# First attention of a six-block decoder kernel: tanh and the first correction kept in PSUM, three sets of banks for the scores by key, two weight tiles fewer split ahead of the loop

## The chip, the cores and the metric

The kernel runs on the 8 cores of one Trainium2 chip, in one launch. The cores do not exchange data. The metric is the device time in microseconds of the slowest core. The profile of an execution gives each core's span (first to last instruction) and the TensorE clock that it was granted, as a share of full speed.

Engines: PE is TensorE (PEld its weight load), DVE is VectorE, ACT is ScalarE, POOL is GpSimd, SP issues most DMAs.

## The reference, cut to what matters

A decoder of two layers works on x of shape (4, 256, 256): attention with rotary embedding, a quantised linear block, a mixture of experts (16 routed and 2 shared), a second attention, a cross attention, a second mixture (64 routed, 2 shared). Only the first attention is touched:

```python
q = (x @ wq).reshape(B, S, H, D)          # B=4, S=256, H=16, D=16, after a layer norm of x
k = (x @ wk).reshape(B, S, H, D)
v = (x @ wv).reshape(B, S, H, D)
q = apply_rope(q)
k = apply_rope(k)
scores = jnp.einsum('bqhd,bkhd->bhqk', q, k) / math.sqrt(D)
scores = scores + causal[None, None, :, :]
attn = jax.nn.softmax(scores, axis=-1)
out = jnp.einsum('bhqk,bkhd->bqhd', attn, v).reshape(B, S, E)
return out @ wo
```

## The kernel before, in words

Each core takes one batch entry (two cores share one) and computes the first attention for all 256 queries and all 16 heads. Heads go in 8 pairs (`PAIRS`). The work is laid out engine by engine: each stage appends a function to a list for each engine, and the engines meet only at semaphores, so the order on each engine is the order in which its instructions are written.

The first attention (function `attention`, with `rope` true) goes in two passes.

*By query.* `by_query(j)` (L605) has PE compute the scores of pair j with the queries on the partitions; DVE takes the negated row maxima (`maxima`, L907). After each four pairs `split_maxima(g)` (L886 a cast, L888 a subtraction of 16 elements a row) prepares them, PE turns them (`turn_maxima`, L625), and ACT copies them out (`copy_maxima`, L800).

*By key.* `by_key(j)` (L629 to L652: matmuls of L644, L647 and L649, eight in all) computes the scores of pair j again with the keys on the partitions, and subtracts the maxima in the same accumulation. 768 values a partition lie in two PSUM banks, banks 4 and 5 for even j and 2 and 3 for odd j (`bk_banks`). The exponential of a pair is then made from a table value and a correction, because the table's exp alone is not exact enough:

- ACT: tanh of half the scores into `PR[:, j % 4]` in SBUF (L811), then exp of the scores into `TH[:, j % 2]` in SBUF (L814).
- POOL: f = 0.5 exp + 0.5 in place in `TH` (`half_plus_one`, L757).
- DVE (`exponential`): w = (w - 1) f (L895), w = (w + 2) f (L897), both in place in `PR`.
- POOL: 2 w - 1 in place in `PR` (L765), which gives the probabilities.
- PE: `values(j)` (L669, 12 matmuls of 64 columns) multiplies them with V into banks 6 and 7.

PE's order in the loop over j is: by query of the last pair (j = 0); `turn_maxima(1)` and four filler matmuls of 512 columns (j = 2; `keep_clock`, L330: products of a tile of zeros that nobody reads); a share of the next block's work (`aside`: at j = 3 four transposes of a weight, L970, at j = 7 two more, L974); `by_key(j + 1)`; from j = 3 on (`LAG`) `values(j - 3)`. The last three `values` come behind the loop, the last two with four fillers ahead of each. DVE does all eight `maxima` and both `split_maxima` and then the eight `exponential`, and reads the turned weights of the next block (`aw_dve`, L982) last. Then DVE divides (L944, L946), PE projects (L457), DVE adds the residual (L958).

Semaphores around the loop: `s_s2` scores by key ready, `s_near` exp written, `s_th` tanh written, `s_f` f written, `s_b` second correction written, `s_e` probabilities written, `s_av` values done. `by_key(j)` waits for `s_near.at(j - 1)`, that is until ACT has read the scores of pair j - 2.

*Weight tiles.* The mixtures multiply in two parts, a high and a low one. Every tile of weights (128 by 768) is loaded by SP and split by POOL: a rounding copy (`high_weights`, L194) and a subtraction (`low_weights`, L204). `BEFORE` = 5 tiles are split ahead of POOL's part in the attention, 9 more (up to `HELD` = 14) right behind it, while the quantised block runs on the other engines. SP holds back the load of tiles t and t + 1 until tile t - 5 is split.

*The quantised block* (`quantised`) follows the attention: a layer norm, then two linear maps with rounding, for the most part small operations of DVE in a chain, among them L1056 (rounding) and L1061 (clipping) on 128x256 and 128x512 values in SBUF. The first mixture, bound by PE, follows it.

## Time and profile before

| what | us |
|---|---|
| median of 3 runs | 271.16 (270.13 to 272.45) |
| the profiled execution | 269.4 |
| its span on the slowest core (core 4) | 267.6 |
| spans of the eight cores | 258.3 to 267.6 |
| DVE busy on core 4 | 176.9 (66%) |
| PE busy on core 4 | 228.7 (85%) |
| POOL busy on core 4 | 135.2 (51%) |

The profiled execution's own time is 1.8 us above its span: what lies ahead of the first and behind the last instruction. The profile page shows core 4. On that core the first attention runs from the start to about 70.7 us, the quantised block to 102.8, the first mixture to 163, the rest to the end. A line such as L895 is the line of the kernel.

### The profile page before, as it was taken

The page shows a single profiled execution, that of the slowest core. Times are in us where ns is not written, and L with a number is a line of the kernel's source. Part 1 is how long each engine was busy: PE and PEld are TensorE (multiplying, and loading weights), DVE is VectorE, ACT ScalarE, POOL GpSimd, SP SyncE. Part 2 cuts the span into 40 slices and gives each one's busy share as a digit, 9 for nine tenths or more (in the row PEclk, how much of TensorE's full clock was granted, in tenths as well). Part 3 has the DMA queues.
Part 4 walks back from the last instruction along what each step waited for, and adds up shares of the span by engine and source line. Part 5 has one row for each costly group of instructions (what it writes and reads, how often), then busy time and mean ns, then how long its engine had stood idle before and what let it go on. Part 6 is the DMA issues. An engine that isn't in the chain of part 4 may idle for free.

```text
span 267.6 us, 3616 instructions; the slowest of 8 cores (258.3 to 267.6 us)
## 1 busy us (share of the span) xinstructions
PE 228.7 (85%) x1278; PEld 174.7 (65%) x1287; DVE 176.9 (66%) x368; ACT 108.3 (40%) x212; POOL 135.2 (51%) x113
## 2 busy tenths in 40 slices
PE   4799799969859697998999994898997898888885
PEld 1368688857415243997999992656983587666674
DVE  1395868884577456066665679447864666999993
ACT  2355174510201732424234235166623536666641
POOL 9208958878999002028899999200000004665520
PEclk9988678877857887578888888599999999999999
DMA  6983420000495300002433445400000000878600
GB/s 142 288 276 119 133 103 0 2 0 1 133 305 193 118 0 0 2 0 79 156 120 119 120 133 210 129 0 0 2 2 0 0 2 3 238 237 237 225 4 21
DMA packets 10589, 25.78 MB, mean 96 GB/s; under 512 B 1593, under 2 KB 2763, under 8 KB 10443
## 3 DMA queue, kind: packets, MB, share of 16 engines
q1 hardware_dynamic: 9867, 23.35, 27.8%
q10 hardware_dynamic: 704, 2.20, 3.0%
q8 instruction: 10, 0.16, 0.2%
q14 instruction: 8, 0.07, 0.1%
HBM read 25.42 MB, written 0.13 MB: 95 GB/s over the span
## 4 chain that ended last, share of the span: by engine, by line
PE 54%; DVE 24%; issue 7%; ACT 7%; DMA 4%; POOL 3%; SPq 0%; ACTq 0%; DVEq 0%
PE PS L226 8%; PE PS L227 7%; PE PS L229 7%; PE PS L330 6%; PE PS L457 5%; PE PS L669 5%; DMA WA<-in_w 4%; DVE m_hidden L1599 3%; ACT W_high L196 3%; DVE temp L341 2%; PE PS L597 2%; PE PS L618 2%; DVE PR L895 2%; POOL TT L757 2%; DVE Y L373 2%
## 5 line engine op out<-in xcount | busy, mean ns | idle before, releaser
L204 POOL TENSOR_TENSOR W_low<-W,W_high 128x768 fp32r<-128x768 f32 x43 | 79.4, 1847 | 70.3 <-ACT W_high L196 67.6
L330 PE MATMUL PS<-filler 128*128 128x512 bf16 x140 | 46.9, 458 | 17.3 <-DVE rstd L343 6.2
L194 POOL TENSOR_SCALAR W_high<-W 128x768 fp32r<-128x768 f32 x32 | 26.7, 834 | 25.6 <-PE PS L229 13.3
L330 PEld LDWEIGHTS PS<-filler 128*128 128x128 bf16 x149 | 14.7, 111 | 37.7 <-DVE rstd L343 9.6
L669 PE MATMUL PS<-V,PR 128*128 128x64 f32 x160 | 22.6, 295 | 2.0 <-POOL PR L765 2.0
L669 PEld LDWEIGHTS PS<-V,PR 128*128 128x128 f32 x160 | 22.2, 216 | 2.8 <-POOL PR L765 2.2
L226 PE MATMUL PS<-m_YT_high,W_high 128*128 128x256 f32 x72 | 22.7, 331 | 1.1 <-DVE PS L1325 1.1
L1325 DVE SCALAR_TENSOR_TENSOR PS<-PS,BI,m_A 128x256 f32<-128x256 f32 x18 | 8.9, 492 | 19.9 <-ACT m_A L1307 19.9
L227 PE MATMUL PS<-m_YT_high,W_low 128*128 128x256 f32 x72 | 21.6, 317 | 0.0
L226 PE MATMUL PS<-W_high,m_YT_high 128*128 128x512 f32 x36 | 15.2, 421 | 4.8 <-issue 3.8
L907 DVE TENSOR_REDUCE nm<-PS 128x2 f32<-128x512 f32 (+1 forms) x24 | 13.5, 596 | 7.2 <-PE PS L618 7.1
L204 DVE TENSOR_TENSOR W_low<-W,W_high 128x768 fp32r<-128x768 f32 x11 | 17.2, 1562 | 1.5 <-ACT W_high L196 1.0
L226 PEld LDWEIGHTS PS<-m_YT_high,W_high 128*128 128x128 f32 x72 | 16.8, 234 | 1.8 <-POOL W_low L204 1.3
L196 ACT ACTIVATE W_high<-W 128x768 fp32r<-128x768 f32 x22 | 17.3, 836 | 0.0
L227 PEld LDWEIGHTS PS<-m_YT_high,W_low 128*128 128x128 f32 x72 | 16.8, 234 | 0.1
L229 PE MATMUL PS<-m_YT_low,W_high 128*128 128x256 f32 x72 | 16.5, 317 | 0.0
L1307 ACT ACTIVATE m_A<-PS,BI 128x256 f32<-128x256 f32 x18 | 8.5, 474 | 17.8 <-PE PS L229 17.8
L1558 ACT ACTIVATE m_hidden_high<-PS 128x256 fp32r<-128x256 f32 x18 | 6.9, 385 | 21.0 <-PE PS L1532 21.0
L1344 DVE SCALAR_TENSOR_TENSOR X<-PS,m_comb,X 128x256 f32<-128x256 f32 x32 | 13.9, 476 | 0.4 <-PE PS L229 0.4
L227 PE MATMUL PS<-W_high,m_YT_low 128*128 128x512 f32 x36 | 14.1, 393 | 0.0
L229 PEld LDWEIGHTS PS<-m_YT_low,W_high 128*128 128x128 f32 x72 | 13.5, 233 | 0.0
L1599 DVE TENSOR_TENSOR m_hidden<-m_hidden,m_comb 128x256 f32<-128x256 f32 x16 | 12.8, 798 | 0.6
(229 smaller groups left out, 549.1 us busy)
## 6 DMA issues: line engine op xcount, KB each, us to landing
W<-in_moe_w SPq DMA_DIRECT2D x27, 768.0 KB, 4.4
WA<-in_w ACTq DMA_DIRECT2D x1, 1024.0 KB, 8.8
WA<-in_w SPq DMA_DIRECT2D x1, 512.0 KB, 9.9
WA<-in_w ACTq DMA_DIRECT2D x1, 512.0 KB, 11.2
R<-in_rows SPq DMA_DIRECT2D x1, 512.0 KB
PR<-in_masks_in ACTq DMA_DIRECT2D x1, 384.0 KB, 6.2
X<-in_x SPq DMA_DIRECT2D x1, 256.0 KB, 5.0
GU<-in_fside SPq DMA_DIRECT2D x1, 256.0 KB, 10.2
```

Of the source, the lines that this page charges most:

```text
L194: eng.tensor_scalar(hi, raw, 1.0, 0.0, ALU.mult, ALU.add).then_inc(s_whp, 1)
L196: eng.activation(hi, raw, ACT.Copy).then_inc(s_wha, 1)
L204: eng.tensor_tensor(WL[:, tile % HELD, :], W[:, tile % RAW, :], WH[:, tile % HELD, :].bitcast(F32), ALU.subtract).then_inc(s_wld if by_dve ...
L226: pe.matmul(dst, l_hi, r_hi, start=start and k == 0, stop=False, skip_group_check=True)
L227: pe.matmul(dst, l_lo, r_hi, start=False, stop=False, skip_group_check=True)
L229: mm = pe.matmul(dst, l_hi, r_lo, start=False, stop=stop and k == n - 1, skip_group_check=True)
L330: pe.matmul(PS[:, bank, :], filler[:, 0:P], filler[:], start=True, stop=True, skip_group_check=True)
L457: mm = pe.matmul(dst, lhs(k), rhs(k), start=start and k == 0, stop=stop and k == KT - 1, skip_group_check=True)
L669: mm = pe.matmul(PS[:, 6 + qt, c], pr[:, p0:p0 + P], values_of[:, kt, c], start=kt == 0, stop=kt == 1 or (rope and qt == 0), skip_group_ch ...
L907: dve.tensor_reduce(nm[:, qt, 2 * j:2 * j + 2], z, AX.X, ALU.max, negate=True).then_inc(s_max.sem, 1)
L1344: dve.scalar_tensor_tensor(X[:, t, :], PS[:, 4 + e % 2, D * t:D * t + D], comb[:, t, e - SH0:e - SH0 + 1], X[:, t, :], ALU.mult, ALU.add). ...
L1599: dve.tensor_tensor(by_expert, by_expert, comb[:, 0, e:e + 2 * TB].unsqueeze(2).to_broadcast([P, 2 * TB, F1]), ALU.mult).then_inc(s_hw, 1)
```

## The change

Five edits, all of them in the first attention:

1. ACT takes exp first (into `TH`, as before) and tanh second, and writes tanh in place into the scores' PSUM banks. It waits for its own exp (`s_near`) between the two.
2. DVE's first correction is in place in PSUM; the second reads PSUM and writes `PR` in SBUF. The wait for `values(j - 4)`, which ACT had ahead of tanh, stands ahead of that second correction.
3. The scores by key have three sets of banks, 4 and 5, 2 and 3, 0 and 1, in turn. `by_key(j)` waits for the second correction of pair j - 3 (`s_b.at(j - 2)`); the first three wait for maxima only.
4. On PE `turn_maxima(1)` goes to bank 6 and is issued at j = 1 behind `by_key(2)`, without the four fillers; all six transposes of the next block's weights are issued at j = 7, behind `values(4)`; two fillers of 128 columns (`keep_clock_narrow`) follow `values` at j = 3 to 6; the fillers behind the loop wait for `s_b` and not for `s_near`.
5. `BEFORE` is 3: three tiles are split ahead of POOL's part in the attention, and eleven behind it.

```diff
--- before.py
+++ after.py
@@ -52,7 +52,7 @@
 RAW = 6
 HELD = 14
 AFTER = 7
-BEFORE = 5
+BEFORE = 3
 LATE = T0 + HELD
 LEAD = 2
 INV_ROOT = 1.0 / DH ** 0.5
@@ -329,6 +329,11 @@
             for _ in range(n):
                 pe.matmul(PS[:, bank, :], filler[:, 0:P], filler[:], start=True, stop=True, skip_group_check=True)
 
+        def keep_clock_narrow(pe, bank, n):
+            for _ in range(n):
+                pe.matmul(PS[:, bank, 3 * P:4 * P], filler[:, 0:P], filler[:, 0:P], start=True, stop=True,
+                          skip_group_check=True)
+
         def keep_clock_beside(pe, bank, chain_steps, counts):
 
             for count in counts:
@@ -539,7 +544,7 @@
 
             def bk_banks(j):
 
-                return 2 if j % 2 else 4
+                return 4 - 2 * (j % 3)
 
             def by_query_probs(j):
                 return PR[:, j % 2, 0:2 * S]
@@ -556,6 +561,9 @@
 
 
             KW = 2 * (S + P)
+
+            def by_key_scores(j):
+                return PS[:, bk_banks(j):bk_banks(j) + 2, :].rearrange("p b c -> p (b c)")[:, 0:KW]
 
             @stages["pe"].append
             def _(pe):
@@ -622,7 +630,7 @@
                 def turn_maxima(g):
                     pe.wait_ge(*s_nl.at(g + 1))
                     for qt in range(QTILES):
-                        mm = pe.transpose(PS[0:2 * GROUP, 4 - 4 * g, P * qt:P * qt + P],
+                        mm = pe.transpose(PS[0:2 * GROUP, 4 + 2 * g, P * qt:P * qt + P],
                                           nmr[g][:, qt, :, :].rearrange("p a h -> p (a h)").bitcast(F32), ident)
                     mm.then_inc(s_nt.sem, 1)
 
@@ -630,10 +638,10 @@
                     g = j // (PAIRS // 2)
                     pe.wait_ge(*s_nc.at(g + 1))
 
-                    if j >= 2:
-                        pe.wait_ge(*s_near.at(j - 1))
-                    elif j == 1:
-                        pe.wait_ge(*s_max.at(QTILES * (PAIRS - 2)))
+                    if j >= 3:
+                        pe.wait_ge(*s_b.at(j - 2))
+                    elif j:
+                        pe.wait_ge(*s_max.at(QTILES * (PAIRS - 3 + j)))
                     scores = PS[:, bk_banks(j):bk_banks(j) + 2, :].rearrange("p b c -> p (b c)")
                     c = 0
                     for ka, kb, qa, qb in by_key_pieces:
@@ -704,18 +712,23 @@
                     for j in range(PAIRS):
                         if j == 0:
                             by_query(PAIRS - 1)
-                        if j == 2:
-                            turn_maxima(1)
-                            keep_clock(pe, 1, 4)
-                        aside["pe"](pe, j)
                         if j + 1 < PAIRS:
                             by_key(j + 1)
+                        if j == 1:
+                            turn_maxima(1)
+                        if j == LAG:
+                            pe.wait_ge(*s_nc.at(2))
                         if j >= LAG:
                             values(j - LAG)
+                        if j == PAIRS - 1:
+                            pe.wait_ge(*s_b.at(PAIRS - 2))
+                            aside["pe"](pe, j)
+                        elif j >= LAG:
+                            keep_clock_narrow(pe, 7, 2)
                     for j in range(PAIRS - LAG, PAIRS):
                         if j > PAIRS - LAG:
 
-                            pe.wait_ge(*s_near.at(PAIRS))
+                            pe.wait_ge(*s_b.at(PAIRS - 1))
                             keep_clock(pe, 4, 4)
                         values(j)
                 else:
@@ -797,7 +810,7 @@
                 def copy_maxima(g):
                     act.wait_ge(*s_nt.at(g + 1))
                     n_q = P * QTILES
-                    act.activation(nmT[g][0:2 * GROUP, 0:n_q], PS[0:2 * GROUP, 4 - 4 * g, 0:n_q], ACT.Copy).then_inc(s_nc.sem, 1)
+                    act.activation(nmT[g][0:2 * GROUP, 0:n_q], PS[0:2 * GROUP, 4 + 2 * g, 0:n_q], ACT.Copy).then_inc(s_nc.sem, 1)
 
                 for j in range(PAIRS):
                     if rope:
@@ -805,13 +818,12 @@
                             copy_maxima(j // 2)
 
                         act.wait_ge(*s_s2.at(j + 1))
-                        z = PS[:, bk_banks(j):bk_banks(j) + 2, :].rearrange("p b c -> p (b c)")[:, 0:KW]
-                        if j >= BUFS:
-                            act.wait_ge(*s_av.at(j - BUFS + 1))
-                        act.activation(PR[:, j % BUFS, 0:KW], z, ACT.Tanh, scale=0.5 * INV_ROOT).then_inc(s_th.sem, 1)
+                        z = by_key_scores(j)
                         if j >= 2:
                             act.wait_ge(*s_b.at(j - 1))
                         act.activation(TH[:, j % 2, :], z, ACT.Exp, scale=INV_ROOT).then_inc(s_near.sem, 1)
+                        act.wait_ge(*s_near.at(j + 1))
+                        act.activation(z, z, ACT.Tanh, scale=0.5 * INV_ROOT).then_inc(s_th.sem, 1)
                     else:
                         act.wait_ge(*s_nb.at(j + 1))
                         if j >= 2:
@@ -889,12 +901,14 @@
 
                 def exponential(j):
 
-                    w, f = PR[:, j % BUFS, :], TH[:, j % 2, :]
+                    u, f = by_key_scores(j), TH[:, j % 2, :]
                     dve.wait_ge(*s_f.at(j + 1))
                     dve.wait_ge(*s_th.at(j + 1))
-                    dve.scalar_tensor_tensor(w, w, 1.0, f, ALU.subtract, ALU.mult).then_inc(s_u.sem, 1)
+                    dve.scalar_tensor_tensor(u, u, 1.0, f, ALU.subtract, ALU.mult).then_inc(s_u.sem, 1)
                     dve.wait_ge(*s_u.at(j + 1))
-                    dve.scalar_tensor_tensor(w, w, 2.0, f, ALU.add, ALU.mult).then_inc(s_b.sem, 1)
+                    if j >= BUFS:
+                        dve.wait_ge(*s_av.at(j - BUFS + 1))
+                    dve.scalar_tensor_tensor(PR[:, j % BUFS, :], u, 2.0, f, ALU.add, ALU.mult).then_inc(s_b.sem, 1)
 
                 def maxima(j):
                     dve.wait_ge(*s_s1.at(j + 1))
@@ -962,14 +976,13 @@
         s_wt = sem("q_weights_transposed")
 
         def aw_pe(pe, j):
-            if j == 3:
+            if j == PAIRS - 1:
                 pe.wait_ge(s_q, 32)
                 for kt in range(KT):
                     for t in range(2):
                         c = 2 * P * kt + P * t
                         mm = pe.transpose(PS[:, 1, c:c + P], GU[:, t, P * kt:P * kt + P], ident)
                 mm.then_inc(s_wt, 1)
-            if j == PAIRS - 1:
                 for t in range(2):
                     mm = pe.transpose(PS[:, 0, P * t:P * t + P], DN[:, t, :], ident)
                 mm.then_inc(s_wt, 1)
```

## Rows read from the trace of the kernel before

**Rows 1.** Cores: span and mean granted TensorE clock.

```profile
core 4: 267.6 us, clock 0.852
core 5: 265.7 us, clock 0.855
```

**Rows 2.** Chain that ended last, core 4: start us, us, what.

```profile
46.05 1.58 DVE PR L895
...
52.20 1.58 DVE PR L895
```

**Rows 3.** Timeline of DVE, core 4: start us, us, engine, line, operation, [idle before <-releaser].

```profile
37.23 0.95 DVE L895 SCALAR_TENSOR_TENSOR PR<-PR,TT 128x768 f32<-128x768 f32 x1
...
47.66 1.46 DVE L897 SCALAR_TENSOR_TENSOR PR<-PR,TT 128x768 f32<-128x768 f32 x1
```

**Rows 4.** Timeline of POOL, core 4.

```profile
46.78 1.53 POOL L757 TENSOR_SCALAR TT<-TT 128x768 f32<-128x768 f32 x1
```

**Rows 5.** Timeline of ACT, core 4.

```profile
49.15 0.81 ACT L814 ACTIVATE TT<-PS 128x768 f32<-128x768 f32 x1 [1.33 <-DVE PR L897]
```

**Rows 6.** Timeline of PE, core 4.

```profile
37.58 0.44 PE L625 MATMUL PS<-C,nmr 128*16 128x128 f32 x2
...
50.10 0.53 PE L644 MATMUL PS<-nmT,head_r 128*128 128x256 f32 x2 [0.43 <-ACT TT L814]
...
51.35 1.71 PE L669 MATMUL PS<-V,PR 128*128 128x64 f32 x12
52.88 0.44 PE L974 MATMUL PS<-C,DN 128*128 128x128 f32 x2
...
56.88 2.26 PE L669 MATMUL PS<-V,PR 128*128 128x64 f32 x12 [2.02 <-POOL PR L765]
...
62.41 1.23 PE L330 MATMUL PS<-filler 128*128 128x512 bf16 x4
63.45 1.71 PE L669 MATMUL PS<-V,PR 128*128 128x64 f32 x12
```

**Rows 7.** Groups by line, DVE, 108 to 164 us, core 4: busy us, mean ns.

```profile
L1325 DVE SCALAR_TENSOR_TENSOR PS<-PS,BI,m_A 128x256 f32<-128x256 f32 x18 | 8.9, 492 | 19.9 <-ACT m_A L1307 19.9
```

**Rows 8.** Timeline of all engines in the first mixture, core 4.

```profile
122.17 1.83 POOL L204 TENSOR_TENSOR W_low<-W,W_high 128x768 fp32r<-128x768 f32 x1
...
122.55 0.49 DVE L1325 SCALAR_TENSOR_TENSOR PS<-PS,BI,m_A 128x256 f32<-128x256 f32 x1
```

**Rows 9.** Timeline of DVE, core 4, between the passes.

```profile
29.26 0.75 DVE L888 TENSOR_TENSOR nmr<-nm,nmr 128x16 fp32r<-128x16 f32 x1
```

**Rows 10.** Timeline of DVE, core 3.

```profile
38.39 1.57 DVE L895 SCALAR_TENSOR_TENSOR PR<-PR,TT 128x768 f32<-128x768 f32 x1 [2.52 <-POOL TT L757]
```

**Rows 11.** Timeline of POOL behind the attention, core 4.

```profile
62.86 0.83 POOL L194 TENSOR_SCALAR W_high<-W 128x768 fp32r<-128x768 f32 x1
...
85.32 1.81 POOL L204 TENSOR_TENSOR W_low<-W,W_high 128x768 fp32r<-128x768 f32 x1
```

**Rows 12.** Timeline of DVE in the quantised block, core 4.

```profile
85.51 2.03 DVE L1056 TENSOR_SCALAR q_R<-q_XS,q_rs 128x256 f32<-128x256 f32 x2
87.57 0.76 DVE L1061 TENSOR_SCALAR q_R<-q_R 128x512 f32<-128x512 f32 x2
```

**Rows 13.** The same on core 5.

```profile
87.14 0.62 DVE L1056 TENSOR_SCALAR q_R<-q_XS,q_rs 128x256 f32<-128x256 f32 x2
```

**Rows 14.** Busy us by stretch, core 3: PE, PEld, DVE, ACT, POOL, then granted clock, DMA.

```profile
46.00:56.00 10.00, 10.00 (x47) 9.52 (x46) 8.34 (x7) 3.48 (x5) 5.69 (x6) 0.50 0.01 2
```

**Rows 15.** Timeline of PE, core 3: two successive starts of by_key.

```profile
41.94 0.77 PE L644 MATMUL PS<-nmT,head_r 128*128 128x256 f32 x2 [3.31 <-ACT TT L814]
...
46.36 0.77 PE L644 MATMUL PS<-nmT,head_r 128*128 128x256 f32 x2
```

**Rows 16.** Timeline of PE, core 2.

```profile
49.59 0.59 PE L644 MATMUL PS<-nmT,head_r 128*128 128x256 f32 x2 [1.26 <-ACT TT L814]
```

**Rows 17.** Timeline of PE, core 0.

```profile
49.23 0.47 PE L644 MATMUL PS<-nmT,head_r 128*128 128x256 f32 x2 [1.25 <-ACT TT L814]
```

## The prediction

> **What bounds the kernel now.** First the spans of the cores. Core 4 ends last with 267.6 us, core 5 follows with 265.7 [rows 1]; both have a mean granted clock of about 0.85, and a gain counts only where it arrives on them. The working below is for core 4, and then for core 5.
>
> Next the chain of waits, from which the reader sees what the loop by key costs. The first correction of a pair starts at 46.05 and that of the pair after the next at 52.20 [rows 2]: 6.15 us for two pairs, 3.07 for one. The timeline of DVE tells why. The same correction takes 0.95 us at 37.23, while the second of 47.66 takes 1.46 [rows 3] and the first of 46.05 takes 1.58 [rows 2]. POOL's operation on 768 values takes 0.83 alone (the same kind on a weight tile, [rows 11]), and 1.53 at 46.78 [rows 4], when DVE was at work since 46.05. DVE ends at 47.62, POOL 0.7 later at 48.31, DVE's next 0.8 later at 49.12. So the two do not overlap: each waits for the other to end. Two corrections at about 0.8 and two POOL operations at about 0.7 make the 3.07 of a pair. Both of DVE's tensor operands lie in SBUF there.
>
> Third the timeline of PE, because the cover matters: `by_key` takes 51.35 - 50.10 = 1.25 us and `values` 52.88 - 51.35 = 1.53 [rows 6], 2.78 of the 3.07. PE idles only 0.43 ahead of one `by_key` in two, and 2.02 ahead of `values(5)` [rows 6]. So DVE and POOL bound the loop, but PE is right behind them.
>
> **The change part by part.**
>
> *Corrections through PSUM.* The mixture has DVE's instruction of this form with PSUM, one SBUF operand and PSUM out: 492 ns for 256 elements, the mean of 18 [rows 7], and 0.49 also at 122.55, inside POOL's 1.83 us of 122.17, which is not longer than its 1.81 elsewhere [rows 8, 11]. With one operand in PSUM they run side by side. For 768 elements I add 512 at about 1.05 ns each: 0.49 + 0.54 = 1.03. The ends are 0.95, the SBUF form alone [rows 3], and 1.58, the SBUF form held up [rows 2]; I take 1.03, because row 7 is the same form. A pair then costs DVE 2 x 1.03 + 0.04 = 2.1 us in place of 3.07, and POOL 2 x 0.83 = 1.7.
>
> The Trainium skill, "VectorE: DVE Perf Modes", section Rules for kernel authors, says to accept the slow rate on a matmul's output or to copy it to SBUF first if many operations follow; that speaks against this edit. Its section on the TRN2 errata prices a PSUM source 62 cycles above an SBUF source, an estimate of 16 x 0.065 = 1.0 us more of DVE over the loop. By it the end does not move, because PE bounds the loop; by the rows the SBUF form costs up to 1.58.
>
> *ACT.* Exp is 0.81 [rows 5]; I take the same for tanh into PSUM, which no row shows (ends: half and double). With the wait between them 0.81 + 0.07 + 0.81 = 1.7 a pair, with double 2.5: below PE's 2.8, so hidden. If it were not, f would still come early, since exp is first now.
>
> *Three sets of banks, and PE's order.* `by_key(j)` waits for the second correction of pair j - 3. At the start this is dearer than before. `turn_maxima(1)` runs at 37.58 to 38.02 [rows 6]; the first correction starts at 37.23 [rows 3], pair 0 is through at 39.3 and pair 1 at 41.4. So PE idles 1.3 us, runs `by_key(3)` 1.25, idles 0.85, and starts `by_key(4)` at 41.45. The four fillers that stood here are gone. From there PE has no wait: `by_key`, `values` and two fillers of 128 columns, which I put at 0.15 (a quarter of 62.41 to 63.45 for four of 512, [rows 6], with something for the switch): 2.93 a pair, four times = 11.7. Behind `values(4)` 1.53 come the six transposes, 0.8 (before: 0.27 for the two of 52.88 and about 0.53 for four), `values(5)` 1.53, fillers 1.04, `values(6)` 1.53, fillers 1.04, `values(7)` 1.71. Sum: 41.45 + 11.7 + 9.2 = 62.35. Before it ended at 63.45 + 1.71 = 65.16 [rows 6]. That is -2.8 us. DVE is not late: scores of pair 7 at 51.5, f at 53.3, corrections through at 55.4, probabilities at 56.3, and `values(7)` starts at 60.6. Nor is the wait for `values(j - 4)`: values(3) ends about 53.1, ahead of the last second correction at 54.4.
>
> *Five tiles to three ahead.* On core 4 POOL still held DVE's 16-element subtraction to 0.75 us at 29.26 [rows 9], where 0.17 would do; with three tiles it has just ended: -0.6, and all behind it moves. On core 3 the first correction waits 2.52 for POOL [rows 10], which had its tiles first; there more is saved. SP's loads of tiles 8 and 9 wait for the split of tile 3, so they go behind the attention; one splits in 2.70 us ((87.13 - 62.86) / 9, [rows 11]) and tile 8 is reached some 13 us after the first, so nobody waits for a load.
>
> *The price of that.* Eleven tiles of 2.70 take 29.7 behind the attention, in place of 24.3. The split begins 1.95 behind the last correction (62.86 against 60.9: 52.20 + 6.15 and 2.55 for the two). Now 55.4 - 0.6 + 1.95 = 56.75, and ends at 86.4; before at 87.13. But the quantised block starts 3.4 earlier, so by its own time POOL goes on 2.7 us longer. That covers L1061, clear before at 87.57 with 0.76 [rows 12]. What cover costs shows in L1056: 2.03 held up on core 4 [rows 12], 0.62 free on core 5 [rows 13], 1.41. I charge +1.4 for L1061 on core 4 (ends: 0 and 3.6, two waits of 1.8).
>
> **Sum.** Core 4: -2.8 - 0.6 + 1.4 = -2.0, span 265.6. Core 5: its first correction is likewise held by POOL's tiles (about -0.9 there), -2.8 for the loop, and both L1056 and L1061 and the small one ahead of them get covered, +1.4 + 1.4 + 0.7: -0.2, span 265.5. So both end at 265.6. The execution goes from 269.4 (1.8 above its span) to 267.4, -0.7%; against the median of 271.16, which is 1.8 above that execution, I forecast 271.2 - 2.0 = 269.2.
>
> **The rivals.**
>
> *A. PE's clock falls in the new gap: slower.* On core 3 the clock was 0.50 for all of 46 to 56, with PE busy throughout [rows 14], and stayed there: `by_key` to `by_key` 46.36 - 41.94 = 4.42 a pair [rows 15], after a wait of 3.31. Core 2 waits 1.26 and its clock falls, its two matmuls taking 0.59 [rows 16]; core 0 waits 1.25 and they take 0.47, it stays up [rows 17]. So such a wait can do it and need not. The change has waits of 1.3 and 0.85 with only 1.25 of work between them, and no fillers there. If the clock falls at 41, the loop costs 4 x (4.65 - 2.93) = 6.9 more and the tail some 5.4 (each `values` 2.4 for 1.53, fillers 1.7 for 1.04): +12.3 against the forecast, less the 3 of POOL that then falls clear of the quantised block: 269.2 + 9.3 = 278.5. If the small fillers help it back after half the loop, 273. I name 275. It decides as soon as either of cores 4 and 5 falls. Against it: PE is dense before and after the gap, and the small fillers follow.
>
> *B. The clock holds where it fell before: faster by more.* `values(5)` takes 2.26 after the wait of 2.02 and 1.71 later [rows 6]: the tail ran partly at the low clock, on core 3 the whole loop. A steady PE avoids that everywhere; if in most executions a core that had fallen early ends last, the gain is PE's 4.42 to about 2.5 a pair, and even half of it, 4 us, less 1 of cover, with -2.0: 266.
>
> *C. DVE and POOL still hold each other up, or PSUM is dear:* 1.58 a correction, 3.2 a pair. Then 37.23 + 8 x 3.2 + 0.85 + 1.71 = 65.4, nothing gained in the loop, -0.6 at the start, +1.4 behind: 272. Rows 8 speak against it.
>
> **How the numbers follow.** A measurement of this kernel tells about 1% from no change, 2.7 us. Chances: the forecast 0.42, its own range 267.5 to 270.5, of which 0.15 lies beyond -1% (a cover that costs nothing gives 267.8); A 0.24, nearly all slower; B 0.25, faster; C 0.09, mostly same. Faster 0.15 + 0.25 = 0.40; slower 0.21 of A and 0.04 of C = 0.25; same 0.35. The range reaches from 265.0 (B with a little more) to 275.5 (A's middle), leaving 0.1 of A and less than 0.1 of B outside.
>
> **What would show it.** L895 and L897 at about 1.03 each, the same whether POOL runs or not; L757 and L765 at 0.83; on core 4 `by_key` at steps of 2.9 us from about 41 without a wait; `values(7)` ending at 61.7; POOL's split ending at 86 and L1061 at about 2.2. Wrong if a correction takes over 1.4, if the steps of `by_key` are 4.4 or more, or if the quantised block on core 4 grows by more than 3.

## The result, and the profile after

The changed kernel is faster. Against the kernel before on the same chip the ratio is 0.9666, with a 95% interval of 0.9582 to 0.9751; on the median of 271.16 us that is 262.1 us, 2.9 below the lower end of the predicted range. The medians of all executions are 265.12 us (259.60 to 267.37) for the changed kernel and 269.81 (267.54 to 272.45) for the one before, a ratio of 0.983; the ratio of 0.9666 counts only executions in which no die is behind the other at a lower clock and which lie within 1.5% of the fastest, and of the changed kernel's nine these are two, of 259.60 and 261.81 us. So the direction is certain and the size is not: 262.1 us by the one, 266.4 by the other. The profiled execution took 264.47 us after and 269.4 before.

The spans of the cores of the changed kernel:

```profile
core 3: 260.5 us, clock 0.933
core 4: 261.0 us, clock 0.920
core 5: 253.6 us, clock 0.960
core 6: 262.7 us, clock 0.909
```

Cores 4 and 5, on which the forecast was worked out [rows 1], have 0.92 and 0.96 now, and core 6 ends last. All eight cores run the same program, so the stages can be compared as means over them, in the one profiled execution of each kernel. Each boundary is the start or end of a named instruction in the timelines (first of the first corrections, last of the second corrections, last `values`, last residual of the attention, last instruction of the quantised block, last of the first mixture, end of the span).

| us, mean of 8 cores | before | after | difference |
|---|---|---|---|
| start to first correction | 38.6 | 37.2 | -1.4 |
| first correction to end of `values` | 30.4 | 23.0 | -7.4 |
| end of `values` to end of attention | 5.3 | 4.9 | -0.4 |
| quantised block | 31.0 | 36.1 | +5.1 |
| first mixture | 53.3 | 52.5 | -0.8 |
| rest | 105.0 | 105.2 | +0.2 |
| span (slowest core) | 263.6 (267.6) | 258.8 (262.7) | -4.8 (-4.9) |

So the loop gave 7.4 us, and the quantised block took 5.1 back. The first line, -1.4, is not to be leaned on: the changed kernel profiled a second time has 35.6 there, 1.6 less than the 37.2 of the table. The timeline of DVE on core 4 shows the first part; it answers to [rows 3]:

```profile
36.87 0.96 DVE L907 SCALAR_TENSOR_TENSOR PS<-PS,TT 128x768 f32<-128x768 f32 x1
37.86 0.96 DVE L911 SCALAR_TENSOR_TENSOR PR<-PS,TT 128x768 f32<-128x768 f32 x1
```

The groups of the profile's page, which shows core 6, give the same for the eight first corrections and for POOL, which took 1.53 at this place before [rows 4]:

```profile
L770 POOL TENSOR_SCALAR TT<-TT 128x768 f32<-128x768 f32 x8 | 6.7, 834 | 14.0 <-ACT TT L824 13.8
L907 DVE SCALAR_TENSOR_TENSOR PS<-PS,TT 128x768 f32<-128x768 f32 x8 | 7.7, 963 | 8.4 <-POOL TT L770 8.4
```

A mean of 963 ns over all eight leaves no room for one of 1.58 as in [rows 2]: in these corrections DVE and POOL no longer hold each other up. What bounds the loop then is PE. Its timeline on core 4 answers to [rows 6]:

```profile
38.97 0.47 PE L652 MATMUL PS<-nmT,head_r 128*128 128x256 f32 x2 [1.27 <-DVE PR L911]
...
40.83 0.47 PE L652 MATMUL PS<-nmT,head_r 128*128 128x256 f32 x2 [0.62 <-DVE PR L911]
...
43.29 0.48 PE L652 MATMUL PS<-nmT,head_r 128*128 128x256 f32 x2
...
45.76 0.48 PE L652 MATMUL PS<-nmT,head_r 128*128 128x256 f32 x2
...
57.02 1.45 PE L677 MATMUL PS<-V,PR 128*128 128x64 f32 x12
```

The reader sees the two waits at the start, 1.27 and 0.62, and then none: one `by_key` every 2.47 us (43.29 to 45.76). `values(7)` ends at 58.47.

The second part, the give-back, is in the same core's timeline of DVE in the quantised block, the answer to [rows 12]:

```profile
80.51 2.61 DVE L1069 TENSOR_SCALAR q_R<-q_XS,q_rs 128x256 f32<-128x256 f32 x2
83.15 2.32 DVE L1074 TENSOR_SCALAR q_R<-q_R 128x512 f32<-128x512 f32 x2
```

and in POOL's, the answer to [rows 11]:

```profile
55.19 0.83 POOL L194 TENSOR_SCALAR W_high<-W 128x768 fp32r<-128x768 f32 x1
...
83.05 1.80 POOL L204 TENSOR_TENSOR W_low<-W,W_high 128x768 fp32r<-128x768 f32 x1
```

POOL splits its eleven tiles from 55.19 to 84.85. The block lies at 63.5 to 99.8 on this core, so the tiles cover its first 21.4 us. Before, nine tiles covered its first 16.5 (70.7 to 87.13).

Core 6, which ends last, shows the third thing:

```profile
37.30 0.47 PE L652 MATMUL PS<-nmT,head_r 128*128 128x256 f32 x2 [1.26 <-DVE PR L911]
...
39.17 0.77 PE L652 MATMUL PS<-nmT,head_r 128*128 128x256 f32 x2 [0.63 <-DVE PR L911]
...
43.80 0.78 PE L652 MATMUL PS<-nmT,head_r 128*128 128x256 f32 x2
...
48.44 0.78 PE L652 MATMUL PS<-nmT,head_r 128*128 128x256 f32 x2
```

Its stretches (busy us of PE, PEld, DVE, ACT, POOL, then the granted clock) say why the same matmuls take 0.77 for 0.47:

```profile
36.00:39.00 3.00, 1.28 (x9) 0.99 (x8) 2.93 (x4) 2.36 (x4) 2.25 (x3) 0.99 0.01 3
39.00:47.00 8.00, 7.83 (x37) 7.48 (x37) 5.70 (x7) 4.12 (x6) 4.18 (x6) 0.50 0.00 0
47.00:56.00 9.00, 9.00 (x44) 8.62 (x45) 3.85 (x4) 2.96 (x4) 3.21 (x4) 0.50 0.01 2
56.00:69.00 13.00, 12.55 (x92) 10.28 (x92) 5.41 (x13) 2.61 (x4) 11.24 (x13) 1.00 0.21 62
```

Behind the two waits the clock fell to its lower level (0.50, 1.2 GHz) and stayed there for 17 us. PE was busy for all of that but some 0.2 us, and the step became 4.64 us. Core 1 fell at the same place and came back after 6.8 us; the other six did not fall. In the kernel before every core fell somewhere between its first correction and the end of `values`, for 3.4 to 30.7 us, 15.1 on average; after, 3.0.

### The profile page after: what moved, and what is told of

Read it like the earlier page. It is cut to its first block, busy times and chain, and to the rows that moved or that the text cites. A ratio compares the mean times of both kernels' runs of the same rounds, so it can differ in the third digit from the quotient of the medians.

```text
span 262.7 us, 3641 instructions; the slowest of 8 cores (253.6 to 262.7 us)
## 1 busy us (share of the span) xinstructions
PE 219.0 (83%) x1291; PEld 166.5 (63%) x1291; DVE 176.5 (67%) x368; ACT 109.0 (42%) x212; POOL 128.8 (49%) x113
## 4 chain that ended last, share of the span: by engine, by line
PE 54%; DVE 28%; issue 7%; ACT 6%; DMA 4%; DVEq 0%; ACTq 0%; SPq 0%
PE PS L677 8%; PE PS L226 7%; PE PS L227 6%; PE PS L229 6%; PE PS L330 5%; PE PS L462 4%; DMA W<-in_moe_w 3%; DVE Y L378 2%; DVE m_hidden L1612 2%; ACT W_high L196 2%; PE PS L626 2%; DVE rstd L348 2%; PE PS L652 2%; DVE st L366 1%; DMA X<-in_x 1%
## 5 line engine op out<-in xcount | busy, mean ns | idle before, releaser
L330 PE MATMUL PS<-filler 128*128 128x512 bf16 x145 | 45.2, 434 | 18.9 <-DVE rstd L348 8.1
L677 PEld LDWEIGHTS PS<-V,PR 128*128 128x128 f32 x160 | 23.6, 228 | 0.4
L677 PE MATMUL PS<-V,PR 128*128 128x64 f32 x160 | 23.8, 306 | 0.0
L226 PE MATMUL PS<-m_YT_high,W_high 128*128 128x256 f32 x72 | 19.3, 291 | 1.4 <-DVE PS L1338 1.4
L227 PE MATMUL PS<-m_YT_high,W_low 128*128 128x256 f32 x72 | 18.4, 278 | 0.0
L226 PEld LDWEIGHTS PS<-m_YT_high,W_high 128*128 128x128 f32 x72 | 13.5, 188 | 2.1 <-POOL W_low L204 1.9
L229 PE MATMUL PS<-m_YT_low,W_high 128*128 128x256 f32 x72 | 14.2, 278 | 0.0
L227 PEld LDWEIGHTS PS<-m_YT_high,W_low 128*128 128x128 f32 x72 | 13.5, 188 | 0.1
L770 POOL TENSOR_SCALAR TT<-TT 128x768 f32<-128x768 f32 x8 | 6.7, 834 | 14.0 <-ACT TT L824 13.8
L907 DVE SCALAR_TENSOR_TENSOR PS<-PS,TT 128x768 f32<-128x768 f32 x8 | 7.7, 963 | 8.4 <-POOL TT L770 8.4
```

The lines of the kernel that those rows point to most:

```text
L226: pe.matmul(dst, l_hi, r_hi, start=start and k == 0, stop=False, skip_group_check=True)
L227: pe.matmul(dst, l_lo, r_hi, start=False, stop=False, skip_group_check=True)
L229: mm = pe.matmul(dst, l_hi, r_lo, start=False, stop=stop and k == n - 1, skip_group_check=True)
L330: pe.matmul(PS[:, bank, :], filler[:, 0:P], filler[:], start=True, stop=True, skip_group_check=True)
L677: mm = pe.matmul(PS[:, 6 + qt, c], pr[:, p0:p0 + P], values_of[:, kt, c], start=kt == 0, stop=kt == 1 or (rope and qt == 0), skip_group_ch ...
```

## The experiments

The stage times of each are means over the eight cores of its profiled execution, times are medians with the lowest and highest. Three groups of kernels ran, each on one chip with the kernel before beside it: 273.58 us (271.89 to 274.50) for the first group, 272.79 (267.44 to 273.73) for the second, 273.27 (270.19 to 274.57) for the third. Where an interval is given, it is that of the ratio to this. The changed kernel itself ran beside the second group only; by its two ratios, 0.9666 and 0.9804, it would take 264.4 to 268.2 us on the chip of the first group. This is an estimate.

### First group: one part at a time

**Five tiles ahead again, all else changed.**

```
-BEFORE = 3
+BEFORE = 5
```

> The changed kernel with BEFORE back at 5 (5 tiles split ahead of POOL's part of the attention, 9 behind). Theory (the gain is the end of the hold-up between DVE and POOL; the two tiles are a trade): on cores whose first f waits for POOL the corrections start up to 2.5 us later, the split behind ends 5.4 us minus that delay earlier, so the quantised block shortens by 1 to 4 us; the whole within 1.5 us of the changed kernel, about 265. Rival (most of the gain came from the three tiles): attention later by 2.5 us or more on most cores and a time of 268 or more. Correction L907 stays at 0.97 under both.

Measured: 264.81 us (263.91 to 273.13). The quantised block took 31.8 in place of 36.1, first correction to end of `values` 23.5. On core 3 the operations behind POOL's last tile are free again:

```profile
72.60 2.78 DVE L378 TENSOR_SCALAR Y<-X,mv,rstd 128x256 f32<-128x256 f32 x2
...
83.58 0.17 DVE L1061 TENSOR_SCALAR q_sc<-q_sc 128x4 f32<-128x4 f32 x1
84.00 0.61 DVE L1069 TENSOR_SCALAR q_R<-q_XS,q_rs 128x256 f32<-128x256 f32 x2
84.65 0.76 DVE L1074 TENSOR_SCALAR q_R<-q_R 128x512 f32<-128x512 f32 x2
```

L378, ahead of it, still takes 2.78. The block is back to 0.8 above the 31.0 of the kernel before, so nearly all of its growth (4.3 of 5.1) belongs to the two tiles that the change moved. As expected, the time is not to be told from that of the changed kernel, and core 1 shows what the two tiles cost in front of the loop:

```profile
35.20 0.97 DVE L907 SCALAR_TENSOR_TENSOR PS<-PS,TT 128x768 f32<-128x768 f32 x1 [2.50 <-POOL TT L770]
...
37.31 0.77 PE L652 MATMUL PS<-nmT,head_r 128*128 128x256 f32 x2 [4.16 <-DVE PR L911]
```

On cores 1, 2, 4 and 7 POOL is still at its tiles when the first correction could start. It waits 2.50, PE then waits 4.1 to 4.2 ahead of `by_key(3)` in place of 1.26, and the clock fell on all four, and on core 0 too, for 6.8 to 10.2 us; in the changed kernel it fell on two cores. This tells what the edit of `BEFORE` does: in the nine profiles with three tiles ahead, 72 cores, no first correction waits for POOL; in the five with five tiles ahead 11 of 40 do (in the kernel before, cores 1 and 3 [rows 10]).

**The kernel before with three tiles ahead.**

```
-BEFORE = 5
+BEFORE = 3
```

> The kernel before with BEFORE 3 alone. Theory: the loop keeps its 3.07 us a pair; up to 2.5 us earlier start on cores 1 and 3, given back by 5.4 us more of POOL's tiles in the quantised block; within 1% of before. Rival: 262 to 266, as the whole change.

Measured: 275.38 us (270.29 to 279.96), 0.7% above the kernel before and not to be told from it. First correction at 36.0 (-2.6), first correction to end of `values` 29.9, quantised block 34.6 (+3.6). The +3.6 is what this part does in the new kernel too. Of the -2.6 only 0.6 is shown to be its work (two of eight cores no longer wait 2.5 for POOL); the mean start of the first correction differs by 1.6 between two executions of the changed kernel alone. The change's gain does not come from this part.

**Tanh and first correction back in SBUF.** The sets of banks, the order on PE and the three tiles stay as changed.

```
 # ACT
-act.activation(z, z, ACT.Tanh, ...)
+act.activation(PR[:, j % BUFS, 0:KW], z, ACT.Tanh, ...)
...
 # DVE
-u, f = by_key_scores(j), TH[:, j % 2, :]
+u, f = PR[:, j % BUFS, :], TH[:, j % 2, :]
```

(The wait on `values(j - BUFS)` goes from DVE to ACT with it, and ACT's wait for its own exp is gone. Exp stays ahead of tanh.)

> The changed kernel with tanh and both corrections back in PR in SBUF; the order on PE, the three sets of banks and the three tiles stay. Theory (port): corrections at 0.95 to 1.57 again, 3.07 us a pair, last correction 8 us later than in the changed kernel, attention 4 to 7 us longer; time 267 to 270. Rival (order and banks do it): pair 2.5 us, time 265 or less.

Measured: 275.01 us (274.81 to 275.84), where 267 to 270 was expected: in the time the whole gain is gone. DVE's timeline on core 2:

```profile
45.84 1.57 DVE L908 SCALAR_TENSOR_TENSOR PR<-PR,TT 128x768 f32<-128x768 f32 x1 [0.73 <-POOL TT L770]
47.45 1.46 DVE L910 SCALAR_TENSOR_TENSOR PR<-PR,TT 128x768 f32<-128x768 f32 x1
...
52.00 1.57 DVE L908 SCALAR_TENSOR_TENSOR PR<-PR,TT 128x768 f32<-128x768 f32 x1 [0.73 <-POOL TT L770]
53.60 1.46 DVE L910 SCALAR_TENSOR_TENSOR PR<-PR,TT 128x768 f32<-128x768 f32 x1
```

Two pairs take 52.00 - 45.84 = 6.16 us, the 6.15 of [rows 2], and first to last correction takes 23.6 in place of 17.7 (before: 24.0). With one SBUF operand 0.96, with two 1.57 beside the same POOL instructions: this is the cause of the shorter corrections, shown by undoing it alone. It is not the whole of the loop's gain. From the first correction to the end of `values` this kernel takes 27.0 us, the changed one 23.0 and the kernel before 30.4. So 4.0 of the 7.4 come back, and 3.4 stay with what was left in place: PE's order, the third set of banks, the fillers, and the clock, which was at its lower level for 8.5 us on the mean of the cores against 15.1 before. No run takes these apart. The time is that of the kernel before all the same, because the block still pays for its eleven tiles (36.2 for 31.0).

**Tiles 6 to 13 split later**, behind the layer norm of the first mixture, so that only three tiles follow the attention.

```
+MID = 6
...
-split_early(pool, range(BEFORE, HELD))
+split_early(pool, range(BEFORE, MID))
...
-split_early(pool, range(HELD, LATE - AFTER))
+split_early(pool, range(MID, LATE - AFTER))
```

> The changed kernel with only 3 tiles split between attention and first mixture (tiles 3 to 5), the other 8 moved behind the layer norm of the first mixture, ahead of that mixture's own. Theory (the quantised block grew from about 31 to 36 us because POOL's tiles hold DVE's small operations up): the block falls to 26 to 28 us, and the whole by 7 to 10 us against the changed kernel, to about 256. Rival (the block grew because its PE clock is low or for its own chain): block 34 to 36, time as the changed kernel or worse, and the mixture waits for tiles.

Measured: 260.87 us (260.14 to 271.78), where about 256 was expected. The quantised block takes 24.0 on every core, 12.1 less than in the changed kernel, 7.0 less than before and 2 less than expected. What follows the mixture takes 110.7 for 105.2, which was not expected. Part of that is the clock, which is shown further down; on the four cores at full clock it is 107.0 to 110.1, so some 3 us are not the clock.

### Second group: the clock, and the old kernel with late tiles

**The changed kernel again.**

> The changed kernel once more, unchanged, as the measure for the other runs on this chip. Both theories: faster than before by 2 to 4% of the time; quantised block 34 to 37 us; corrections 0.97.

Measured: 267.84 us (265.70 to 270.69), ratio 0.9804 (0.9703 to 0.9904), at the lower end of the 2 to 4% expected; whether it is 2% is not certain. The medians give 0.982, as the 0.983 of the first time. Four of eight cores fell in the gap: cores 0, 2 and 6 took 24.7 to 24.8 from the first correction to the end of `values`, core 7 took 29.4, the others 21.6. So the fall costs 3.1 or 7.8 us on the core it hits, and here core 7 was the one that ended last.

**The four wide fillers behind `turn_maxima(1)` put back.**

```
 turn_maxima(1)
+keep_clock(pe, 7, 4)
```

> The changed kernel with four fillers of 512 columns behind turn_maxima(1) again (into bank 7). Theory (in the changed kernel the clock falls in the gap ahead of by_key(3) and by_key(4) on some cores, two of eight in the profile, and costs such a core 3 to 8 us): no core falls to 0.50 between the first correction and the end of the loop, the longest attention shrinks from about 29.5 to 22 us (first correction to last values), median 0 to 2 us better. Rival (the fillers cost PE time, gap does no harm): 0 to 1 us worse, the same number of falls.

Measured: 268.50 us (263.55 to 270.59), ratio 0.9676 (0.9581 to 0.9771). No core fell: all eight took 21.5 to 21.6. Core 6, where they fill the first wait:

```profile
34.81 0.81 PE L330 MATMUL PS<-filler 128*128 128x512 bf16 x3
36.02 0.47 PE L652 MATMUL PS<-nmT,head_r 128*128 128x256 f32 x2 [0.39 <-DVE PR L912]
...
37.88 0.48 PE L652 MATMUL PS<-nmT,head_r 128*128 128x256 f32 x2 [0.62 <-DVE PR L912]
...
40.33 0.48 PE L652 MATMUL PS<-nmT,head_r 128*128 128x256 f32 x2
```

The wait of 1.26 becomes 0.39, the one of 0.62 stays, and the matmuls keep 0.48. In the stages it is clear; in the times it can't be told from the changed kernel (0.9676 against 0.9804, intervals that overlap; the median is 0.7 higher and not 0 to 2 lower, as expected).

**The narrow fillers taken out.**

```
-keep_clock_narrow(pe, 7, 2)
+pass
```

> The changed kernel without the two fillers of 128 columns behind values at j = 3 to 6. Theory (they cost PE 0.1 us a pair and are there to bring a fallen clock back): cores that fell stay at 0.50 for the whole loop, 4.4 us a pair, their attention 5 us longer than in the changed kernel; cores that did not fall gain 0.4 us. Rival: they do nothing, all within 0.5 us.

Measured: 268.10 us (266.61 to 278.31). The five cores that did not fall took 21.1 or 21.2, 0.4 less; on the three that fell (1, 3 and 7) the clock came back only among the last `values` with their wide fillers: 34.0, 35.7 and 34.1, with 27.3 to 30.7 us at the lower level. Core 3's stretches (columns as above):

```profile
40.00:48.00 8.00, 7.74 (x37) 7.44 (x38) 5.77 (x7) 4.69 (x6) 4.85 (x7) 0.55 0.01 2
48.00:56.00 8.00, 8.00 (x38) 7.62 (x38) 3.85 (x4) 2.39 (x4) 2.64 (x4) 0.50 0.00 0
56.00:64.00 8.00, 8.00 (x40) 8.00 (x40) 4.22 (x8) 0.95 (x2) 6.40 (x10) 0.50 0.00 1
```

From 48 to 64 us PE is busy all the time and stays at 0.50: the kernel before did the same [rows 14]. The two matmuls of 128 columns a pair cost 0.4 us over the whole loop and save 5 to 11 where the clock has fallen (24.7 to 29.5 with them), about twice the 5 expected. The block gives some 4 of that back: it takes 31.6 to 32.1 on the three late cores and 35.8 to 36.4 on the others, since POOL is through earlier by the block's own time.

**The kernel before with tiles 6 to 13 later** (the same diff of `MID`, on the old kernel).

> The kernel before with only tile 5 split between attention and first mixture, tiles 6 to 13 moved behind the mixture's layer norm. Theory (POOL's tiles hold DVE up in the quantised block of the kernel before too, its 31 us being 24 and 7 of hold-up): block 24 us, time 5 to 8 us less than before. Rival (only the changed kernel suffers): block 31, no gain.

Measured: 269.15 us (267.48 to 269.90), ratio 0.9844 (0.9729 to 0.9958): faster, though not surely by 2%, and by less than the 5 to 8 us expected. The quantised block takes 24.0, as with the changed loop, and the loop stays at 30.4; what follows the mixture takes 107.5 and 108.4 on the two cores at full clock there, some 3 us more than before, and more on the others. So the block's time hangs on where POOL's tiles lie and not on the loop.

### Third group: the parts put together

**Tiles later, and the wide fillers** (both diffs on the changed kernel).

> The changed kernel with both: four fillers behind turn_maxima(1), and tiles 6 to 13 split behind the mixture's layer norm. Theory (two separate losses of the changed kernel, the fallen clock in the gap and POOL's tiles over the quantised block): no fall in the loop, 21.6 us from the first correction to the last values on every core, block 24.0, what follows the mixture 3 us longer on cores without a lower clock; the slowest core some 10 us below the changed kernel: 256 to 259. Rival (the gains do not add, since one hides the other): 260 or more.

Measured: 259.35 us (256.06 to 266.78), ratio 0.9387 (0.9331 to 0.9444): 6.1% below the kernel before, and below the changed kernel too (0.9666 and 0.9804, whose intervals lie above this one). The loop takes 21.6 on all cores, the block 24.0, what follows the mixture 107.7. Here the block's DVE can be set side by side on core 3. The changed kernel:

```profile
64.55 1.42 DVE L372 TENSOR_SCALAR half<-mv 128x2 f32<-128x2 f32 x1
...
66.09 0.80 DVE L346 SCALAR_TENSOR_TENSOR temp<-rstd,half 128x1 f32<-128x1 f32 x2
66.92 1.73 DVE L348 SCALAR_TENSOR_TENSOR rstd<-temp,rstd 128x2 f32<-128x2 f32 x1
68.69 2.78 DVE L378 TENSOR_SCALAR Y<-X,mv,rstd 128x256 f32<-128x256 f32 x2
...
80.49 2.60 DVE L1069 TENSOR_SCALAR q_R<-q_XS,q_rs 128x256 f32<-128x256 f32 x2
```

POOL's instruction beside the first of these:

```profile
64.15 1.80 POOL L204 TENSOR_TENSOR W_low<-W,W_high 128x768 fp32r<-128x768 f32 x1
```

This kernel, with POOL through with its three tiles:

```profile
71.80 0.17 DVE L373 TENSOR_SCALAR half<-mv 128x2 f32<-128x2 f32 x1
...
72.33 0.35 DVE L347 SCALAR_TENSOR_TENSOR temp<-rstd,half 128x1 f32<-128x1 f32 x2
72.72 0.16 DVE L349 SCALAR_TENSOR_TENSOR rstd<-temp,rstd 128x2 f32<-128x2 f32 x1
72.91 0.74 DVE L379 TENSOR_SCALAR Y<-X,mv,rstd 128x256 f32<-128x256 f32 x2
...
79.64 0.62 DVE L1071 TENSOR_SCALAR q_R<-q_XS,q_rs 128x256 f32<-128x256 f32 x2
```

From L372 to the end of L378 the layer norm takes 6.9 us (64.55 to 71.47), and here 1.85 (71.80 to 73.65). An operation on two numbers a partition takes 1.42 instead of 0.17 when a POOL instruction of 1.8 is under way: L372 ends at 65.97, POOL's at 65.95. So it waits for that instruction's end. Not every operation does: the reduction of L1060 takes 1.22 beside POOL and 1.22 without it. The Trainium skill's page "SBUF — State Buffer", section Who interferes with whom, puts it as a lock that holds for the whole instruction, for DVE instructions with two SBUF inputs and for those in a two-port mode; the corrections (0.96 with one SBUF operand, 1.46 to 1.58 with two) and L378 (2.78 for 0.74) agree with it.

**Five tiles ahead, tiles 8 to 13 later, fillers.**

```
-BEFORE = 3
+BEFORE = 5
+MID = 8
+keep_clock(pe, 7, 4)
```

> As the run before, but 5 tiles ahead of the attention and tiles 5 to 7 behind it, so 3 in that place again. Theory: block 24, two tiles (5.4 us of POOL) less over what follows the mixture, which gets 1 us shorter; first correction up to 2.5 us later on cores where POOL is late: within 1.5 us of the run before. Rival (three tiles ahead are worth much): 3 us more.

Measured: 262.62 us (259.15 to 263.46), ratio 0.9554 (0.9456 to 0.9652). Loop 21.7, block 24.0, three tiles behind the attention as in the one above. That is 3.3 us above it, with intervals apart, where 1.5 at most was expected and 3 was the rival's number. The stages do not bear the rival out: the first correction starts at 36.9 for 37.4. What follows the mixture takes 110.3 for 107.7, and six of the eight cores had the 0.81 shown below; the two at full clock took 105.2 and 106.0. One core, number 7, waited 2.50 for POOL and its clock fell, in spite of the fillers, for 3.4 us.

**Three tiles ahead, tiles 8 to 13 later, fillers** (five tiles behind the attention).

> As the first of this call, but 5 tiles between attention and mixture (3 to 7) and tiles 8 to 13 behind. Theory: POOL goes on 5.4 us longer, over the layer norm at the head of the quantised block, whose five small operations it holds up: block 27 to 29, what follows the mixture 1 us shorter; 2 to 3 us worse than the first. Rival (tiles in the block cost nothing by themselves): block 24.

Measured: 260.01 us (258.23 to 272.77). Block 28.8, what follows the mixture 105.9, both as expected; no core fell.

**Five tiles ahead and fillers, nothing later** (nine tiles behind the attention).

> The changed kernel with the four fillers and BEFORE 5. Theory: no fall in the loop; block 31.8 for 36.2, first correction at most 2.5 us later; so about 2 to 4 us better than the changed kernel with the fillers alone, 263 to 266. Rival (the three tiles are part of the gain): 267 or more.

Measured: 266.27 us (263.93 to 268.54), just above the 263 to 266 expected. Block 31.5. Two cores fell in the loop against the expectation: core 5 for 10.2 us, after its first correction had waited 0.80 for POOL, and core 6 for 3.4. In the three profiles with these fillers and three tiles ahead none of 24 cores fell. Put together, the block takes 24.0 us with three tiles behind the attention, 28.8 with five, 31.5 to 31.8 with nine and 36 with eleven.

### What the rest of the spans hides

In several executions some cores have a granted clock of 0.81 over a long stretch, at another place each time. Core 4 of the kernel before had it from 15 to 175 us, but for stretches at 0.50; a stretch out of that:

```profile
90.00:100.00 10.00, 8.40 (x39) 4.03 (x39) 5.40 (x17) 5.18 (x10) 0.00 (x0) 0.81 0.12 47
```

In the run with late tiles of the first group cores 2 to 5 had it behind the mixture, as core 2 shows:

```profile
170.00:250.00 80.00, 72.64 (x381) 57.31 (x381) 59.93 (x117) 40.12 (x81) 20.48 (x11) 0.81 0.28 80
```

and core 1 of the same execution had not:

```profile
170.00:250.00 80.00, 68.93 (x407) 53.21 (x407) 62.00 (x123) 41.05 (x84) 21.35 (x11) 1.00 0.26 80
```

Where it lies over what follows the mixture, that stretch takes some 111 us for 105 (the experiment with five tiles ahead, core 1 against core 5: 110.7 and 104.9). That is more than the 4.8 of the whole change, and it falls on old and new kernels alike. So differences of 1 or 2% between medians of four or five executions decide little here; the stage times of cores at full clock decide more.

## Why the prediction was wrong, point by point

**The step that failed is the first one: the loop was sized on core 4, in an execution in which that core's PE ran at a reduced clock.** The clock of 0.85 of cores 4 and 5 [rows 1] was no property of these cores. In that one execution they ran at 0.81 from 15 to 175 us; after, they ran at 0.92 and 0.96, and in 21 further executions of the kernel before the core that ended last was any of 2 to 7. The durations of PE in [rows 6], from which the forecast made its 2.93 a pair and its tail of 9.2, are those of 0.81. On core 4 the forecast has 25.1 us from the first correction to the end of `values` (62.35 - 37.23) and the run has 21.6. Of the 3.5 between them 1.8 lie in the four steps of `by_key` (11.7 against 4 x 2.47), 1.4 in the tail (9.2 against 7.8), 0.3 ahead of `by_key(4)`. Before it was 27.9, so the gain there is 6.3 and not 2.8; over the eight cores it is 7.4. Core 4's mixture got 5.2 us shorter as well (60.5 to 55.3) with its clock, and not by the change.

- *Corrections through PSUM:* right in kind and nearly in size. 0.96 each against 1.03, POOL 0.83, ACT's tanh into PSUM 0.80. Undoing this alone brings 1.57 back, and 4.0 of the loop's 7.4. The 62 cycles that the Trainium skill, "VectorE: DVE Perf Modes", in its section on the TRN2 errata, puts on a PSUM source do not show: 0.96 from PSUM, 0.95 from SBUF [rows 3].
- *Waits ahead of the fourth and fifth `by_key`:* 1.27 and 0.62 against 1.3 and 0.85. Steps of 2.47 against 2.93: the term that was mis-sized (`values` 1.71 in [rows 6], 1.45 here).
- *Five tiles to three ahead:* the mechanism is right, and so is the -0.6 as a mean: two cores in eight waited 2.5 for POOL and now none does. But it was worked out from the small subtraction of core 4 [rows 9], and on that core the start moved by 0.36 (37.23 to 36.87).
- *The price of that:* the second size that was far off. The forecast found when POOL would be through (86.4; it was 84.85) but not how much of the block that covers. The block began 7.2 us earlier on core 4, not 3.4, so by the block's own time POOL goes on 4.9 us longer and not 2.7: the larger gain of the loop makes its own price larger. The one operation that was charged was charged rightly (+1.4; L1061, now L1074, went from 0.76 to 2.32, +1.6). What was put at nothing is the rest: 1.4 us more in the layer norm, 0.8 at L1037, 0.6 at L1056 (lines of the kernel before). Core 4's block grew from 32.1 to 36.3, the mean by 5.1, above the 3 that the prediction named as showing it wrong. Every small operation under the cover has to be counted, not only the one at its end.
- *Rival B* has the direction and a part of the mechanism: the clock holds where it fell before, 15.1 us at the lower level become 3.0. But most of the gain is not that. The shortest that any core took with the old loop is 27.2 us (core 0 of the kernel before with tiles later), and a core of the changed kernel that did not fall takes 21.6. By this estimate 5.6 of the 7.4 are the shorter loop itself and some 2 the clock. Rival B's number, 266, is close to the 266.4 of the medians; that is luck, since its gain of 4 beside -2.0 was too small for the loop and its cover of 1 too small for what is given back.
- *Rival A* was right that the clock can fall in the new gap: 2 of 8 cores in one execution, 4 of 8 in the other. A fall cost 3.1 to 7.9 us and not 12.3. The prediction had allowed for the narrow fillers with a case of half, and they are the reason: on 13 fallen cores of four profiles with them the lower level lasted 6.8 to 17.1 us, without them 27.3 to 30.7, and the loop took 12.8 to 14.5 us more (34.0 to 35.7 for 21.2). The kernel before had such falls on every core, so a fall on some cores is still a gain.
- *Rival C:* no hold-up, PSUM not dear. It did not happen.

The two misses have opposite signs, and they are coupled. With the mean gain of the loop and the mean start, -8.8, and the forecast's +1.4, the result would have been 7.4 below; the profiles show 4.8.

**What stays open.** Why some cores are granted 0.81 for 95 to 160 us, and whether a kernel can avoid it. Which of PE's order, the third set of banks and the fillers holds the 3.4 us of the loop that did not come back with the corrections in SBUF. Whether the wide fillers alone make the changed kernel faster: the stages say so, the times can't. Whether five tiles ahead alone do: the block gets 4.3 shorter, but more cores are held up and fall ahead of it. And why what follows the mixture takes 107.7 in the best kernel at nearly full clock, for 105.2: there POOL's last split ends 23 us behind the end of the mixture on core 3 (169.92 against 146.8), and 10 in the changed kernel, so it may again be DVE under POOL; with six tiles in place of eight split late it is 105.9. That is argued, and no run took it apart.

## What to carry to other kernels

When DVE and GpSimd take turns on a loop, look at how many of DVE's operands lie in SBUF: with the score tile left in PSUM the same correction took 0.96 us beside POOL, for 1.57. When work of POOL is moved, list every small operation of DVE that it will lie over, not only the one at its end. And before a sum is made on the core that ends last, ask with the granted clock of all cores whether it is last by the program or only in that execution.

## What the runs showed of the hardware that was not expected

- PE can stay at the lower level (1.2 GHz) while busy without a gap, as from 48 to 64 us on core 3 of the kernel without narrow fillers; there the level lasted 27 to 31 us on three cores. With two matmuls of 128 columns a pair, the two executions of the changed kernel show it back after 6.8 us on four cores and after 17.1 on two.
- The clock fell behind waits of 1.26 and 0.63 with one `by_key` between them, on some cores; on others behind the same two waits, equal to 0.02 us, it did not: 11 of 32 cores fell in the four profiles with these two waits. With the first wait at 3 to 4.2 us, where POOL held the first correction 2.5 back, all ten cores of four profiles fell.
- DVE operations on 2 numbers a partition can wait for the end of POOL's instruction, 1.42 for 0.17 us, while a reduction of 1024 numbers did not (1.22 with and without POOL).
- A granted clock of 0.81, between the two levels, stretched over 95 to 160 us on some of the cores, in the longest with stretches at 0.50 in between.
